# Three-layer cross network: order of GpSimd's preparation work, and how x and its selectors are split into two transfers

**Profiler page.** How to read it: one execution, slowest core, us unless ns; L and a number is a source line. 1 busy time by engine, 2 the same in 40 slices (tenths; PEclk the granted TensorE clock), 3 DMA queues, 4 the chain that set the end, 5 groups by cost and what they waited for, 6 DMA issues and landing times.

```text
span 88.5 us, 1660 instructions; the slowest of 8 cores (87.6 to 88.5 us)
## 1 busy us (share of the span) xinstructions
PE 84.0 (95%) x501; PEld 64.6 (73%) x501; DVE 68.4 (77%) x219; ACT 52.6 (59%) x164; POOL 65.0 (74%) x75
## 2 busy tenths in 40 slices
PE   5999979999999999999999999999999999999980
PEld 5985516544788887887888888788788788878660
DVE  4485873889188997998898698699599868899521
ACT  3673186591787588288388559737828847921310
POOL 1285489999998888859858968877985896897000
PEclk9999999999999999999999999999999999999999
DMA  1898999999996000000000000000000000000010
GB/s 34 174 244 224 281 317 326 314 334 308 340 325 248 24 4 0 0 0 15 4 0 0 7 0 0 0 0 4 0 0 0 0 0 0 7 4 0 0 30 7
DMA packets 3521, 7.91 MB, mean 89 GB/s; under 512 B 682, under 2 KB 1258, under 8 KB 3384
## 3 DMA queue, kind: packets, MB, share of 16 engines
q1 hardware_dynamic: 3460, 7.72, 29.4%
q10 hardware_dynamic: 52, 0.08, 0.3%
HBM read 7.70 MB, written 0.10 MB: 88 GB/s over the span
## 4 chain that ended last, share of the span: by engine, by line
PE 81%; DMA 8%; POOL 3%; SPq 2%; DVE 1%; issue 1%; ACT 0%; POOLq 0%; DVEq 0%
PE vbank L357 9%; PE vbank L358 9%; PE vbank L359 9%; DMA w0pair<-w 8%; PE sbank L355 8%; PE sbank L354 8%; PE sbank L353 7%; PE Sbank L327 6%; PE Sbank L375 3%; PE vbank L355 3%; PE vbank L354 3%; PE vbank L353 3%; PE l1bank L394 3%; PE vbank L394 2%; POOL xhl L728 1%; SPq L263 1%
## 5 line engine op out<-in xcount | busy, mean ns | idle before, releaser
L611 DVE SCALAR_TENSOR_TENSOR acc<-vbank,xcol,acc 128x128 f32<-128x128 f32 x168 | 46.0, 344 | 6.4 <-PE vbank L359 6.0
L481 ACT ACTIVATE prod<-sbank,xcol 128x128 f32<-128x128 f32 x128 | 36.4, 370 | 16.6 <-PE sbank L355 16.3
L683 POOL TENSOR_TENSOR prod<-prod,prod 128x512 f32<-128x512 f32 x24 | 31.0, 1292 | 3.3 <-ACT prod L481 0.8
L357 PE MATMUL vbank<-w1h,x1l 128*128 128x512 f32 (+1 forms) x37 | 15.6, 421 | 0.0
L358 PE MATMUL vbank<-w1h,x1h 128*128 128x512 f32 (+1 forms) x37 | 14.1, 380 | 0.0
L359 PE MATMUL vbank<-w1l,x1h 128*128 128x512 f32 (+1 forms) x37 | 14.1, 380 | 0.0
L673 POOL TENSOR_TENSOR w1l<-w1raw,w1h 128x512 fp32r<-128x512 f32 (+1 forms) x10 | 12.2, 1250 | 0.1
L353 PE MATMUL sbank<-w1h,x1h 128*128 128x512 f32 x29 | 11.7, 404 | 0.0
L355 PE MATMUL sbank<-w1h,x1l 128*128 128x512 f32 x29 | 11.4, 393 | 0.0
L354 PE MATMUL sbank<-w1l,x1h 128*128 128x512 f32 x29 | 11.4, 392 | 0.0
L696 POOL TENSOR_TENSOR prod<-prod,acc 128x256 f32<-128x256 f32 x7 | 5.2, 738 | 5.1 <-DVE acc L611 5.1
(11 more groups left out here) (90 smaller groups left out, 116.2 us busy)
## 6 DMA issues: line engine op xcount, KB each, us to landing
w1raw<-w SPq DMA_DIRECT2D x9, 256.0 KB, 8.5
w2raw<-w SPq DMA_DIRECT2D x4, 512.0 KB, 14.5
xd<-xdiag SPq DMA_DIRECT2D x1, 1280.0 KB, 12.3
w2raw<-w SPq DMA_DIRECT2D x1, 448.0 KB, 16.2
w0pair<-w SPq DMA_DIRECT2D x1, 384.0 KB, 7.5
w0pair<-w SPq DMA_DIRECT2D x2, 128.0 KB, 3.9
w0pair<-w SPq DMA_DIRECT2D x1, 256.0 KB, 5.3
w1raw<-w SPq DMA_DIRECT2D x1, 192.0 KB, 8.2
```

The source lines that it names most:

```text
L357: pe.matmul(out, l, wh, start=True, stop=False)
L481: op = act.activation(out[:, e * M:(e + 1) * M], sbank[k % RING][:, e * M:(e + 1) * M], ACT.Copy, scale=xcol[:, j * F + f + e:j * F + f + ...
L611: op = dve.scalar_tensor_tensor(a, src, x, a, ALU.mult, ALU.add)
L683: pool.tensor_tensor(p[:, :], o[:, :], p[:, :], ALU.add).then_inc(adds_done[j], 1)
```

**Timings so far.**

| | before |
|---|---|
| median time | 91.09 us |
| lowest time | 90.49 us |
| the profiled execution's own time | 90.25 us |
| its span on the slowest core (core 3) | 88.5 us |
| spans of the eight cores | 87.6 to 88.5 us |
| granted TensorE clock, mean of core 3 | 0.998 of full speed |
| TensorE matmul busy | 84.0 us (95%) |
| VectorE busy | 68.4 us (77%) |
| ScalarE busy | 52.6 us (59%) |
| GpSimd busy | 65.0 us (74%) |
| chain that ended last | PE 81%, DMA 8%, POOL 3% |
| first transfer of x (SyncE's queue) | 117 KB |
| second transfer of x (ScalarE's queue) | 78 KB |

**Task.**

```python
B, F0, D = (256, 39, 16)            # the input has 512 samples: (512, 39, 16)
filters = [f0, f1, f2]              # (39*39, 128), (128*39, 128), (128*39, 128)
x0 = inputs
xk = inputs
outs = []
for W in filters:
    b, f, d = x0.shape
    g = xk.shape[1]
    z = jnp.einsum('bfd,bgd->bfgd', x0, xk).reshape(b, f * g, d)
    cur = jnp.einsum('bpd,pm->bmd', z, W)
    outs.append(cur)
    xk = cur
result = jnp.concatenate(outs, axis=1)
return jnp.sum(result, axis=-1)
```

**Patch.** GpSimd now subtracts the heads from the second half of x after three of its four weight sums, and then does the fourth sum and `w0res`. The first transfer holds the selectors of the base and of chunk 0 (`SEL_FIRST` of eight byte matrices) and the first half of x; the second holds the other six matrices and the second half. Copies of selectors that arrive with the second transfer wait for it.

```diff
--- before.py
+++ after.py
@@ -33,6 +33,8 @@
 REST_ROW = 64
 ROWS_HL = REST_ROW + F
 SEL = (PT + 1) * P // 4
+SEL_FIRST = 2
+AT_FIRST = SEL_FIRST * P // 4
 W0_PARTS = [(0, 1), (1, 2), (2, 4), (4, 7)]
 
 
@@ -75,9 +77,9 @@
 SEL_PARTS = [(-1, 0), (0, 1), (2, 4)]
 SEL_BY_DVE = (1, 2)
 SEL_BY_ACT = (4, PT)
-SYM_AFTER = [[], [0], [1, 2, 3]]
+SYM_AFTER = [[], [0], [1, 2]]
 SPLIT = [(0, -1), (0, 0)]
-X_PARTS = [(0, SEL + BW), (SEL + BW, SEL + N)]
+X_PARTS = [(0, AT_FIRST + BW), (AT_FIRST + BW, SEL + N)]
 X1L_AT = {(1, 1): 1}
 Y1_AT = {(2, 1): 1}
 SUM_AT = {(j + 1, 6): j for j in range(TILES - 2)}
@@ -244,11 +246,15 @@
             return slice(k * BW, (k + 1) * BW)
 
         def x_in(c0, c1):
-            return xrow[:, SEL + c0:SEL + c1]
+
+            at = AT_FIRST if c1 <= BW else SEL
+            return xrow[:, at + c0:at + c1]
 
         def sel_in(t0, t1):
 
-            return xrow[:, 0:SEL].bitcast(U8).rearrange("p (t r) -> p t r", r=P)[:, t0 + 1:t1 + 1, :]
+            at = 0 if t1 < SEL_FIRST else BW
+            c0, c1 = (t0 + 1) * P // 4, (t1 + 1) * P // 4
+            return xrow[:, at + c0:at + c1].bitcast(U8).rearrange("p (t r) -> p t r", r=P)
 
         def sel_out(row, t0, t1):
             return sel[row:row + F, t0 + 1:t1 + 1, :]
@@ -492,6 +498,7 @@
             head_x(0)
             head_x(1)
             act.wait_ge(gap_ready, 2)
+            act.wait_ge(x_loaded[1], 16)
             act.activation(sel_out(0, *SEL_BY_ACT), sel_in(*SEL_BY_ACT), ACT.Copy).then_inc(sel_act_ready, 1)
             copy_half_base(0)
             copy_half_base(1)
@@ -627,6 +634,7 @@
             rest_x(0)
             rest_x(1)
             dve.wait_ge(gap_ready, 2)
+            dve.wait_ge(x_loaded[1], 16)
             dve.tensor_copy(sel_out(0, *SEL_BY_DVE), sel_in(*SEL_BY_DVE)).then_inc(sel_dve_ready, 1)
             dve.tensor_copy(sel_out(REST_ROW, *SEL_BY_DVE), sel_in(*SEL_BY_DVE)).then_inc(sel_dve_ready, 1)
             half_product(0)
@@ -705,6 +713,8 @@
             pool.wait_ge(x_loaded[0], 16)
             pool.wait_ge(zeros_ready, 1)
             for part, (t0, t1) in enumerate(SEL_PARTS):
+                if t1 >= SEL_FIRST:
+                    pool.wait_ge(x_loaded[1], 16)
                 if part:
                     pool.wait_ge(sel_ready, 2 * part)
                 if part > 1 and SYM_AFTER[part - 1]:
@@ -716,6 +726,13 @@
                     pool.wait_ge(sel_ready, 2 * part + 2)
                     for k in SYM_AFTER[part]:
                         symmetrise(k)
+            pool.wait_ge(x_loaded[1], 16)
+            pool.wait_ge(head_ready, HEADS)
+            pool.wait_ge(w0sym_ready, len(W0_PARTS) - 1)
+            pool.tensor_tensor(xhl[REST_ROW:ROWS_HL, BW:N], x_in(BW, N), xhl[0:F, BW:N].bitcast(F32),
+                               ALU.subtract).then_inc(rest_ready, HEADS // NB)
+            pool.wait_ge(rest_ready, HEADS)
+            symmetrise(len(W0_PARTS) - 1)
             pool.wait_ge(w0sym_ready, len(W0_PARTS))
             last = RES_ROWS - RES_PAIRS
             pool.tensor_copy(w0res[:, :], w0sym[0:RES_ROWS, RES, :]).then_inc(w0res_ready, 1)
@@ -723,11 +740,6 @@
             pool.tensor_tensor(w0res[last:RES_ROWS, :], w0sym[last:RES_ROWS, RES, :], w0res[last:RES_ROWS, :].bitcast(F32),
                                ALU.subtract).then_inc(w0res_ready, 1)
             pool.wait_ge(w0res_ready, 2)
-            pool.wait_ge(x_loaded[1], 16)
-            pool.wait_ge(head_ready, HEADS)
-            pool.tensor_tensor(xhl[REST_ROW:ROWS_HL, BW:N], x_in(BW, N), xhl[0:F, BW:N].bitcast(F32),
-                               ALU.subtract).then_inc(rest_ready, HEADS // NB)
-            pool.wait_ge(rest_ready, HEADS)
             for i in range(NG):
                 rest_w1(i)
             for j in range(TILES):
@@ -779,7 +791,7 @@
             diag[b * D:(b + 1) * D, :, b, :F] = tiles[:, b * D:(b + 1) * D, :].transpose(1, 0, 2)
             diag[b * D:(b + 1) * D, :, b, F] = 1
 
-        xrows = np.concatenate([selects, rows], axis=1)
+        xrows = np.concatenate([selects[:, :AT_FIRST], rows[:, :BW], selects[:, AT_FIRST:], rows[:, BW:]], axis=1)
         arrays = (xrows, xcols, diag.reshape(TILE, -1), w0, w1, w2)
         in_maps.append({n: np.ascontiguousarray(a) for n, a in zip(_INS, arrays)})
```

**After the run.** Faster: a run takes 1.0% less time than it did.

The changed kernel takes 89.98 us against 91.09 us. The ratio is 0.9896 with a 95% interval of 0.9863 to 0.9929, so 1.0% came off. The predicted time was 90.2 us. Four of the eleven executions of the kernel before and three of the changed one were disturbed and longer; they are in the medians, but the ratio compares the others, whose means are 90.72 and 89.83 us, so the gain is about 0.9 us.

A forecast was written before the change was run, and what follows sets the result against it. The prediction took a chain of weight landing, GpSimd's sum and rest of x, and TensorE's second half as the bound. Moving the rest ahead gives 0.95 us, ScalarE holds some back, 0.65 to 0.95 us remain: 90.2 us, range 89.4 to 91.1.

The forecast's parts named there:

- 0.65 to 0.95 us taken off: Whole kernel: the gain expected to reach the end, as TensorE is nearly always busy after the pair of matmuls.
- the chain runs from the landing of the weights: Layer 0 start: weights land at 10.04 us, GpSimd sums by 11.11, rest of x from 12.13, TensorE's shift waits until 13.45.
- the rest of x fits into GpSimd's idle time: GpSimd before the last sum: the rest's 1.28 us, moved ahead, fit into 1.98 us of idleness; the sum stays put.
- The first shift of the second half: TensorE: the shift follows the pair of matmuls at 11.63, so starts at about 12.5 us, 0.95 us sooner.
- The copy of the base: ScalarE: the copy starts at about 13.35 us and not at 13.99, held by the third weight head until 13.29.
- the product fed by it: After the copy of the base: the product of 14.63 us moves to about 14.0.
- The pair of matmuls that takes this product: TensorE: the pair at 15.75 us starts near 14.8, with z ready at 14.7.
- ScalarE's third weight head: ScalarE: runs until 13.29 us and holds some of the gain back by delaying the copy of the base.
- TensorE carries the gain from there to the end: From the pair of matmuls to the end TensorE is nearly always busy, so 0.65 to 0.95 us should reach the end.
- the smaller first transfer gives nothing: First transfer of x: may start the shifts some tenths sooner, but that ends in the wait for weights at 10.04 us.
- The way to slower: Second transfer, 107 KB not 78: lands near 6.5 us, delays the first half over 1 us beyond slack; kernel takes 92.0 us.

**Why the prediction was right.**

Some names first. A head is the leading part of an operand, which ScalarE makes; a rest is what is left when the head is subtracted. The last sum is GpSimd's addition of the two orders of the last part of the first layer's weights, and it waits for their transfer. A shift is TensorE's matmul with the selectors, the first step of a chunk. The residual weights and products are those of the first layer's seventh, smaller chunk.

The main cause of the measured 0.9896 is the order of work on GpSimd. In the kernel before, the subtraction that makes the rest of the second half of x, 1.28 us long, stood behind the last sum, and TensorE's second half waited for that subtraction (until 13.45 us on the slowest core). The second layer therefore began 11.68 to 11.71 us after the sum started on seven of eight cores, and on no core of the changed kernel did the first shift of the second half wait for this subtraction. With the last weights sent later in both kernels, the old order took 1.0167 times the time of the kernel before (from two executions) and the new one 1.0028, and the second layer began 11.65 to 11.69 us after the sum in the one and 10.25 to 10.32 us after it in the other. How much of the 0.9896 is the order and how much the new transfers wasn't measured there. An estimate from the trace of the kernel before, with the three bounds given below: with the shorter distance its latest core would begin the second layer at 21.09 us and not at 21.80, which is 0.7 us of the 0.9 us gained.

The predicted time of 90.2 us with 0.65 to 0.95 us taken off was close to the measured 89.98 us and about 0.9 us. The steps one by one:

- That the chain runs from the landing of the weights over the sum, the residual weights and the rest of x to the first shift of the second half was right for the slowest core, 3. On four of the other cores the path from the first head of x was as late within about 0.1 us, so there was next to nothing to gain there.
- That the rest of x fits into GpSimd's idle time was right. It ran at 8.58 for 1.27 us on core 4 of the changed kernel, and the sum followed at 9.93. It did not fit everywhere. On core 0, where GpSimd had waited 0.66 us for the weights of the third sum as well, the last sum began only at 10.54, and the second layer still began at 20.93, as there is slack.
- The first shift of the second half was to start at about 12.5 us, behind the pair of matmuls before it. In the chain it stands right behind this pair, at 12.72 on core 4 and at 12.91 on core 3. The copy of the base was put at 13.35 and came at 13.32 on core 4 (13.19 on core 3), the product fed by it was put at about 14.0 and came at 13.93 (13.82).
- The pair of matmuls that takes this product, at 15.75 before, was to start near 14.8. On core 3, whose rows the prediction had read, it came at 14.95. On the two slowest cores after, 4 and 5, it came at 15.28 and 15.24, and there the step failed: a wait that the prediction doesn't name had become the last. The product was ready at 14.62 on core 4 (13.93 plus 0.69), so ScalarE's third weight head, which the prediction took for what holds the pair back, cost nothing. It was the first weight head, which waited 3.64 us for its transfer until 11.08, with the head of the residual products behind it in program order until 11.62. Where that wait was the last, the second layer began 10.24 to 10.25 us after that weight head: on these two cores, and on the slowest one with only the order changed (21.79 us).
- That TensorE carries the gain from there to the end was right: the span is 66.6 to 66.7 us more than the start of the second layer, before and after.
- That the smaller first transfer gives nothing was argued from the wait for the last weights, which the change itself takes off the path. After it, four cores (0, 1, 3 and 7) begin the second layer 16.90 to 17.03 us after the first head of x, so an earlier landing of x would count there. The first head started 0.06 us sooner on the mean of 32 cores, in a spread of half a microsecond. In a second set of runs, taken side by side, the new transfers alone measured 0.9946 (0.9899 to 0.9993), the new order alone 0.9955 (0.9912 to 0.9997) and both 0.9945 (0.9906 to 0.9985). So how much of the time the transfers take off isn't settled: the traces show no mechanism of half a per cent in them, and the times don't exclude one. Averaged over all eight cores the span fell by about 0.1 us with either and by 0.2 us with both, from 87.68 to 87.48 us.
- The way to slower, a second transfer that lands near 6.5 us and holds the selector copies back, didn't come. Only on core 3 did ScalarE wait for it, 0.41 us until 5.10, and the second layer began at 21.00 there.

That the size came out is in part luck. It was read from one core of one execution with late weights, while the time is that of the slowest of eight cores, and after the change that is another core with another wait: the traced pair gained 0.48 us (21.80 to 21.32), less than the predicted 0.65, and in the second set of runs the whole change gave half the gain of the first.

The size of the gain depends on when the weights land. Three times bound each core, and the latest decided: the first head of x plus about 16.95 us, the last sum plus 11.68 us (10.26 us in the new order), and the first weight head of the second layer plus 10.25 us. The three distances were read from these traces, and together they give the start of the second layer within 0.1 us on 55 of 56 cores in seven traced executions (the kernel that moved the rest ahead of the residual split is not among them). On the 56th, core 6 after, it came 0.35 us later: ScalarE there waited 0.63 us for the second weight transfer too. The change of the order lowers only the second of the three, so it pays on cores with late weights. As the time is that of the slowest of eight cores, it pays more in the time than on the average core, whose second layer began at 21.26 us before and at 21.00 us after. That the second set showed half the gain fits this: with the sum in its old place it began between 8.36 and 9.97 us there with the new transfers, and between 8.35 and 9.81 us with the old ones, against 9.24 to 10.11 us in the first. The kernel before itself was not traced in the second set, so it is an inference.

**What to carry to other kernels.**

In a queue served in program order, put work whose inputs are there ahead of work that waits for a transfer: the wait then hides it, and the time of the landing loses weight. Then look for the next instruction of that kind, as it sets the new end; here it is ScalarE's first weight head ahead of the residual head. With many cores the time is that of the slowest, so read the distances on all of them, and force the suspected wait late in both kernels when its natural time varies more than the effect. An effect that the slowest core hides in its noise can show in the mean over all cores.

**What the runs showed of the hardware.**

The same transfer can arrive over 1.5 us apart on the cores of one execution. With the new transfers and the old order the last sum, which waited for its weights on both, began at 8.36 us of core 6's own span and at 9.97 us of core 2's. A first transfer smaller by a quarter (88 instead of 117 KB) let its first reader start 0.06 us sooner on the mean of 32 cores (3.87 against 3.93 us), while single cores lay between 3.62 and 4.17 us.
